# Rescheduling the last stage of a GNN and mixture-of-experts kernel: order of pairs, gate computation and row loads

## The diff under test

- **Gates unbroken.** route is no generator any more: each group's gates are computed in one go, at the turn of pairs 0, 6, 16 and 24 (AHEAD), on VectorE and on ScalarE.
- **Gates with fewer instructions.** The multiplications by head take one instruction with a fourth dimension in place of four. The layer norm's mean is folded into one instruction; its scale is applied before the sum over heads, its shift (summed over heads once, at the start) after it. The four scores are compared in three instructions, with differences of shifted columns, in place of 24. Without the chosen rows' part a group has 38 instructions in place of 64, with it 47 in place of 78. Eight more instructions stand ahead of group 0, among them a memset of u16 over all blocks.
- **Order of pairs.** VectorE and SyncE take the pairs as 0, 2, 1, 4, 3, ..., 48, 47: an odd pair's copy comes after the next even pair.
- **Loads freed of stores.** SyncE loads pair g + 9 as soon as pair g is mixed, ahead of the store of pair g, and no longer waits for a store to complete. VectorE waits for the store of pair g - 9 before it writes a slot of ring_x again, and GpSimd waits for the mixing of pair g - 9 only.
- **Chosen rows from pair 24 on** in place of 14: pairs 14, 16, 18, 20 and 22 load whole rows now, 1024 KB in place of 512 KB, and are mixed with four terms in place of two.

```diff
@@ schedule
-        AHEAD = (0, 6, 17)
-        ROUTE_STEPS = (3, 3, 3, 3)
-        chosen_rows = lambda g: g % 2 == 0 and g >= 14
+        AHEAD = (0, 6, 16, 24)
+        chosen_rows = lambda g: g % 2 == 0 and g >= 24
...
+        turns_of_pairs = [0] + [g + d for g in range(2, PAIRS, 2) for d in (0, -1)]
...
@@ gpsimd, before the indirect transfers of a pair
-                        pool.wait_ge(s_rout[r], 16 * (g // SLOTS))
+                        pool.wait_ge(s_step, steps_after[g - SLOTS])
@@ sync
-                for g in range(PAIRS):
+                for g in turns_of_pairs:
                     r = g % SLOTS
-                    sp.wait_ge(s_step, steps_until[g + 1])
+                    sp.wait_ge(s_step, steps_after[g])
+                    if g + SLOTS < PAIRS and not chosen_rows(g + SLOTS):
+                        load_rows(g + SLOTS)
                     if g < PAIRS - 1:
                         sp.dma_start(out[...], ring_x[:, r]).then_inc(s_rout[r], 16)
...
-                    if g >= 1 and g + SLOTS - 1 < PAIRS and not chosen_rows(g + SLOTS - 1):
-                        sp.wait_ge(s_rout[(g - 1) % SLOTS], 16 * ((g - 1) // SLOTS + 1))
-                        load_rows(g + SLOTS - 1)
@@ scalar
-                node_exps(0)
-                node_std(0)
-                gate_exps(0)
                 for g in range(PAIRS):
+                    for q, first in enumerate(AHEAD):
+                        if g == first:
+                            node_exps(q)
+                            node_std(q)
+                            gate_exps(q)
                     if g % 2:
                         diagonals(g)
-                    q = group_of(g) + 1
-                    if q < len(SPANS):
-                        for step, at in ((node_exps, 0), (node_std, 1), (gate_exps, 3)):
-                            if g == min(AHEAD[q - 1] + at, SPANS[q][0] - 1):
-                                step(q)
@@ vector, route(q)
-                    for j in range(NH):
-                        heads = slice(j * NE, (j + 1) * NE)
-                        nc.vector.tensor_tensor(sm[:, :, heads], rows_q[:, :, heads],
-                                                both[:, 0, sl, j:j + 1].broadcast_to([P, n, NE]), ALU.mult)
...
+                    nc.vector.tensor_tensor(by_head(sm[:, :, 0:HE]), by_head(rows_q[:, :, 0:HE]), per_head(both[:, 0, sl]), ALU.mult)
+                    link(nc.vector.tensor_tensor(by_head(a16), by_head(HG[:, sl, 0:HE]), per_head(both[:, 1, sl]), ALU.mult))
...
-                    for lo in range(NE):
-                        yield
-                        for hi in range(lo + 1, NE):
-                            link(nc.vector.tensor_tensor(beat, gt[:, :, lo:lo + 1], gt[:, :, hi:hi + 1], ALU.is_ge))
-                            link(nc.vector.tensor_tensor(wins[:, :, lo:lo + 1], wins[:, :, lo:lo + 1], beat, ALU.add))
-                            link(nc.vector.tensor_tensor(beat, gt[:, :, lo:lo + 1], gt[:, :, hi:hi + 1], ALU.is_lt))
-                            link(nc.vector.tensor_tensor(wins[:, :, hi:hi + 1], wins[:, :, hi:hi + 1], beat, ALU.add))
...
+                    for d, o in ((1, 1), (2, 6), (3, 11)):
+                        ins = nc.vector.tensor_tensor(u16_q[:, :, o:o + NE - d], gt[:, :, 0:NE - d], gt[:, :, d:NE], ALU.is_ge)
+                    link(ins)
+                    nc.vector.tensor_tensor(place, u16_q[:, :, 1:5], u16_q[:, :, 0:4], ALU.subtract)
+                    nc.vector.tensor_tensor(other, u16_q[:, :, 6:10], u16_q[:, :, 4:8], ALU.subtract)
+                    link(nc.vector.tensor_tensor(held, u16_q[:, :, 11:15], u16_q[:, :, 8:12], ALU.subtract))
...
@@ vector, the pairs
-                for g in range(PAIRS):
+                for g in turns_of_pairs:
                     r = g % SLOTS
...
+                    for q, first in enumerate(AHEAD):
+                        if g == first:
+                            route(q)
                     if g % 2:
                         dve.wait_ge(s_mix, g // 2 + 1)
+                        if g >= SLOTS:
+                            dve.wait_ge(s_rout[r], 16 * (g // SLOTS))
                         nc.vector.tensor_copy(flat2(ring_x[:, r]), ps[:, g // 2 % 4]).then_inc(s_step, 1)
```

More of the change, by code:

```diff
@@ L1457, in build @@
         chosen_number = lambda g: sum(chosen_rows(k) for k in range(g))
-        steps_until = [sum(1 if k % 2 else 2 * terms(k) for k in range(g)) for g in range(PAIRS + 1)]
+        turns_of_pairs = [0] + [g + d for g in range(2, PAIRS, 2) for d in (0, -1)]
+        assert sorted(turns_of_pairs) == list(range(PAIRS))
+        steps_after, steps_so_far = {}, 0
+        for g in turns_of_pairs:
+            steps_so_far += 1 if g % 2 else 2 * terms(g)
+            steps_after[g] = steps_so_far
         group_of = lambda g: sum(g >= g1 for _, g1 in SPANS)
@@ L1758, in gate_exps @@
                     act.wait_ge(s_rv, 2 * q + 2)
[L1759 removed]
+                    score = small[:, 1, sl, 2 * NE:3 * NE]
+                    nc.scalar.activation(score, score, ACT.Exp).then_inc(s_re, 1)
                 def diagonals(g):
@@ L1925, in _ @@
                 link(nc.vector.scalar_tensor_tensor(own, own, 0.2, own, ALU.mult, ALU.max))
+                link(nc.vector.tensor_scalar(row16[:, 1], row16[:, 3], 1.0 / NH, None, ALU.mult))
+                link(nc.vector.tensor_reduce(row16[:, 0, 0:NE], row16[:, 4].rearrange("p (h e) -> p e h", e=NE), AX.X, ALU.add))
+                link(nc.vector.tensor_scalar(row16[:, 0, 0:NE], row16[:, 0, 0:NE], 1.0 / NH, None, ALU.mult))
+                for x in range(NE):
+                    nc.vector.memset(row16[:, 0, NE + x:NE + x + 1], float(NE - 2 - x))
+                link(nc.vector.memset(u16, 0.0))
                 def route(q):
@@ L1951, in route @@
                     link(nc.vector.tensor_tensor(sm[:, :, HE:CH], sm[:, :, HE:CH], both[:, 1, sl], ALU.add))
                     link(nc.vector.tensor_scalar(em, sm[:, :, HE:CH], 1e-16, None, ALU.add))
[L1953 to L1957, removed]
+                    nc.vector.reciprocal(em, em)
@@ L1962, in route @@
-                    link(nc.vector.tensor_tensor(a16, t16, over(m[:, :, 1:2]), ALU.subtract))
+                    link(nc.vector.tensor_reduce(m[:, :, 1], t16, AX.X, ALU.add))
+                    link(nc.vector.scalar_tensor_tensor(a16, over(m[:, :, 1:2]), -1.0 / HE, t16, ALU.mult, ALU.add))
                     link(nc.vector.tensor_tensor(t16, a16, a16, ALU.mult))
@@ L1984, in route @@
+                    link(nc.vector.tensor_tensor(gt, gt, beta, ALU.add))
+                    place, lost, ex, other = (t16[:, :, j * NE:(j + 1) * NE] for j in range(4))
+                    held = a16[:, :, 0:NE]
                     link(nc.vector.tensor_reduce(m[:, :, 1], gt, AX.X, ALU.max))
-                    link(nc.vector.tensor_tensor(ex, gt, m[:, :, 1:2].broadcast_to([P, n, NE]), ALU.subtract))
+                    link(nc.vector.tensor_tensor(ex, gt, four(m[:, :, 1:2]), ALU.subtract))
@@ new lines, in route @@
+                    ends, mids = (lambda v: v[:, :, 0:NE:NE - 1]), (lambda v: v[:, :, 1:3])
+                    chosen = any(chosen_rows(g) for g in range(g0, g1))
+                    if chosen:
+                        link(nc.vector.scalar_tensor_tensor(other[:, :, 0:2], mids(lost), 1.0, ends(lost), ALU.add, ALU.mult))
+                        link(nc.vector.tensor_scalar(other[:, :, 1:2], other[:, :, 1:2], -1.0, float(NE - 1), ALU.mult, ALU.add))
+                        link(nc.vector.tensor_tensor(other[:, :, 0:2], other[:, :, 0:2],
+                                                     first_row[:, sl].unsqueeze(2).broadcast_to([P, n, 2]), ALU.add))
+                        link(nc.vector.tensor_copy(row_at[:, sl], other[:, :, 0:2]))
@@ L2037, in _ @@
                                 n += 1
-                    if q + 1 < len(SPANS) and g >= AHEAD[q]:
-                        at = g - AHEAD[q]
-                        last_turn = g == SPANS[q + 1][0] - 1
-                        for _ in range(12 if last_turn else ROUTE_STEPS[at] if at < len(ROUTE_STEPS) else 0):
-                            next(groups[q + 1], None)
         end_phase()
```

75 lines of the change are left out of this document (30 added, 45 removed).

## The program it belongs to

```python
agg = segment_sum(msg, dst) + b_gat                       # 16 values per node: 4 heads x 4 experts
scores = _layernorm(agg, ln_gamma, ln_beta).reshape(M, HEADS, NUM_EXPERTS).mean(1)
topk_s, topk_i = jax.lax.top_k(scores, TOP_K)             # 2 of 4 experts
w = jax.nn.softmax(topk_s, axis=-1)
for ei in range(NUM_EXPERTS):
    g = jnp.where(topk_i == ei, w, 0.0).sum(-1)
    hh = jax.nn.gelu(x @ W1[ei] + b1[ei], approximate=False)
    out = out + g[..., None] * (hh @ W2[ei] + b2[ei])
```

## Baseline

| | |
|---|---|
| median of 3 runs | 8293.42 us (8293.16 to 8294.1) |
| span of the profiled execution | 10757.3 us |
| PE / PEld busy in it | 2354.0 us (22%) / 1918.9 us (18%) |
| DVE / ACT busy in it | 3773.2 us (35%) / 1979.6 us (18%) |
| POOL busy in it | 6413.3 us (60%) |
| DMA over the span | 1573.35 MB, 146 GB/s |
| mean granted TensorE clock, core 0 | 0.705 |

### Its profile

How to read it: one execution, slowest core, us unless ns; L and a number is a source line. 1 busy time by engine, 2 the same in 40 slices (tenths; PEclk the granted TensorE clock), 3 DMA queues, 4 the chain that set the end, 5 groups by cost and what they waited for, 6 DMA issues and landing times.

```text
span 10757.3 us, 49102 instructions
## 1 busy us (share of the span) xinstructions
PE 2354.0 (22%) x10310; PEld 1918.9 (18%) x10310; DVE 3773.2 (35%) x7766; ACT 1979.6 (18%) x3186; POOL 6413.3 (60%) x6399
## 2 busy tenths in 40 slices
PE   1122000000300000000300000000635556665664
PEld 0111000000300000000300000000524445554553
DVE  4556655543333333332333333333501111111125
ACT  1111111111411111111311111111301111111112
POOL 4655666676477777776477777776473443333343
PEclk9999999998655555555655555555857677777787
DMA  4444555555555555555555555555621111111126
GB/s 134 158 158 167 174 180 179 177 197 169 177 192 187 187 187 187 187 187 170 168 193 187 187 188 187 187 187 178 198 49 44 35 32 45 45 43 40 45 72 182
DMA packets 589401, 1573.35 MB, mean 146 GB/s; under 512 B 137512, under 2 KB 378388, under 8 KB 550484
## 3 DMA queue, kind: packets, MB, share of 16 engines
q1 hardware_dynamic: 302196, 877.99, 22.6%
q0 software_dynamic: 285488, 678.64, 21.9%
q10 hardware_dynamic: 1584, 15.48, 0.4%
HBM read 810.67 MB, written 760.96 MB: 146 GB/s over the span
## 4 chain that ended last, share of the span: by engine, by line
DVE 14%; PE 13%; another core or an unknown queue 11%; issue 11%; POOL 1%; DMA 1%; ACT 1%; SPq 0%; DVEq 0%; POOLq 0%; ACTq 0%
DVE ps L1215 12%; PE ps L1642 6%; PE ps L1653 6%; POOL acc L1083 1%; PE ps L1690 1%; DMA onehot<-feature_table 0%; ACT work L1705 0%; DVE work L1244 0%; DVE acc L1254 0%; PE ps L1165 0%; DVE stats L1260 0%; ACT acc L1768 0%; DMA x_normed_t<-keep_within_node 0%; DVE acc L2031 0%
## 5 line engine op out<-in xcount | busy, mean ns | idle before, releaser
L1083 POOL DMA_INDIRECT acc<-feature_table,staged_indices x4608 | 4689.0, 1018 | 2148.5 <-issue 1596.4
L1215 DVE SCALAR_TENSOR_TENSOR ps<-ps,keep_within_node,acc 128x256 f32<-128x256 f32 x4692 | 2310.1, 492 | 3589.7 <-DVE ps L1215 1432.6
L1545 POOL DMA_INDIRECT acc<-attention_table,idx x1024 | 986.2, 963 | 1445.5 <-DVEq L1841 1134.9
L1003 ACT COPY acc<-ps 128x1024 f32<-128x1024 f32 x787 | 796.9, 1013 | 3782.4 <-DVE ps L1215 3280.5
L1127 PE MATMUL ps<-work,carry_from_partition 128*128 128x256 f32 x4 | 2.4, 714 | 4400.9 <-ACT work L1003 4400.9
L1642 PE MATMUL ps<-work 128*128 128x256 f32 x3136 | 801.8, 401 | 706.1 <-issue 519.5
L1800 DVE TENSOR_TENSOR acc<-ps,acc 128x512 f32<-128x512 f32 x196 | 135.6, 692 | 2177.8 <-DMA onehot<-feature_table 1022.1
L1653 PE MATMUL ps<-work,onehot 128*128 128x256 f32 x3136 | 763.0, 391 | 345.2 <-issue 331.1
L1127 PEld LDWEIGHTS ps<-work,carry_from_partition 128*128 128x128 f32 x4 | 1.0, 311 | 4401.8 <-ACT work L1003 4401.8
L1642 PEld LDWEIGHTS ps<-work 128*128 128x128 f32 x3136 | 627.9, 201 | 855.2 <-issue 572.3
L1705 ACT ACTIVATE work<-ps,eb_sb 128x256 f32<-128x256 f32 x784 | 307.7, 475 | 2200.3 <-remote 1161.6
(11 more groups left out here) (393 smaller groups left out, 3020.1 us busy)
## 6 DMA issues: line engine op xcount, KB each, us to landing
unning_features_of_edges<-acc SPq DMA_DIRECT2D x195, 2048.0 KB
unning_features_of_edges<-work SPq DMA_DIRECT2D x96, 2048.0 KB
acc<-feature_table,staged_indices POOLq DMA_INDIRECT x4608
expert_rows<-acc SPq DMA_DIRECT2D x196, 256.0 KB
onehot<-feature_table SPq DMA_DIRECT2D x147, 256.0 KB
feature_table<-acc SPq DMA_DIRECT2D x98, 256.0 KB
acc<-attention_table,idx POOLq DMA_INDIRECT x1024
work<-expert_rows SPq DMA_DIRECT2D x14, 1024.0 KB
```

What stands on the lines that cost most here:

```text
L1003: nc.scalar.copy(sums_out[slot][:, 4 * j:4 * j + w].rearrange("p c f -> p (c f)"), ps[:, b:b + 2].rearrange("p a f -> p (a f)")[:, 0:w * D ...
L1083: nc.gpsimd.indirect_dma_start(out=rows_in[r][:, k], out_offset=None, in_=table, in_offset=bass.IndirectOffsetOnAxis(ap=staged[:, r, k:k + ...
L1215: nc.vector.scalar_tensor_tensor(state[k % HELD], state[(k - 1) % HELD if k else before], keep1[:, c + k:c + k + 1], rows_in[r][:, k], ALU ...
L1545: nc.gpsimd.indirect_dma_start(out=rows[:, i % 2, c], out_offset=None, in_=gat_table, in_offset=bass.IndirectOffsetOnAxis(ap=idx[1][:, sta ...
```

## Measured

The kernel now needs 0.59% less time.

The changed kernel takes 8240.02 us (median of 4 runs, 8234.98 to 8248.03), the kernel before 8293.29 us (median of 4, 8284.57 to 8294.1). The ratio is 0.9941 with a 95% interval of 0.993 to 0.9953: 0.6% faster, about 49 us. The forecast was 8245 us, with 8215 to 8277 as its range.

The account below looks back on a forecast made before the run. DVE was taken to set the pace until group 3 ends (10626 us), then just-in-time DMA loads; 10626 + 66 + 17.5 - 3 = 10708 against 10757.3 us. That 49 us, less 1 for doubt, gave 8245 us, range 8215 to 8277.

Parts of the forecast that it names:

- that of group 0: First gates: slow 1.40 us links stay, 3.5 us of preamble added, pair 0 ends near 10523 us; saving 7 us.
- stretch A: 10467 to 10527 us, group 0's gates: DVE instructions start 1.40 us apart, tied to the small gathers of node rows.
- The lower bound: Group 0's gates as a chain at 0.25 us a link: 10 us, where the slow pace gave 36 us.
- Rival 4: Slow 1.40 us step spreads through groups 1 to 3 with freed loads: stage 65 us slower, 8360 us; chance 0.08.
- Groups 1 to 3: Gates of these groups on DVE, counted by instruction and scaled by columns: 15, 19.5 and 21.5 us, together 56 us.
- I put 8 us for all of them: Pairs up to group 3's end: DVE's remaining waits, those for the first odd pair after each group, 8 us in all.
- The rest: Behind group 3: 19.9 MB at 300 GB/s, 66 us, plus 17.5 us of tail less 3 us, ending at 10708 us.
- my third bound: TensorE behind group 3: 12 odd pairs at 5.4 us are 65 us, at 3.6 us 43.
- Stretch C: 10660 to 10745 us: 266 GB/s, engines about 82% busy, loads just in time because SP waits for a store's completion.
- Rival 1: DMA engines bound the stage from pair 0 on at 266 GB/s: gain 30 us, 8263 us; chance 0.20.
- Rival 2: Slow step gone, group 0 takes 15 us, DMA near 325 GB/s throughout: gain 75 us, 8218 us; chance 0.14.
- Rival 3: No change: DMA idle during unbroken gates, 45 us or more behind pair 0, eats the gain: 8280 to 8293; chance 0.10.

Follow-up runs that it names:

- the second profile: The kernel before, unchanged, profiled again: 8288.61 us, span 8286.9 us.
- the disturbed execution: The first profiled execution of the kernel before, unchanged, on which the prediction was built: span 10757.3 us.
- The run with direct rows: Changed kernel, node rows of groups 2 and 3 by one plain transfer each, not 64 gathers (other rows than the right ones): 8215.74 us, ratio 0.9911.

## Afterwards

### Why the prediction was right, and where not

The sign and the size are right (49 us by the ratio, 48 forecast), but that the size came out so close is luck. Up to the end of group 3 I forecast a gain of 32 us (10658.3 to 10626) and it is 18 (165.7 us behind the last expert result before, 147.5 after); behind it I forecast 17 us (99 to 82) and it is 30 (96.2 to 66.3). The two errors, 14 and 13 us, cancel, and three of the reasons are wrong: that of group 0, that of the chosen rows and that of the order of pairs.

*The profiled execution.* I took stretch A as the kernel's own. In the second profile group 0 steps at 0.25 us. Nor are the small gathers enough to cause a step of 1.40 us, as I had it: from 8119 to 8128 us of the second profile they fill 84.4% of the DMA engines' time, next to almost no loads, and group 2's comparisons (L1980 to L1983) run then at 0.25 us each. What made the step stays open. The lower bound that I had set aside, a chain at 0.25 us, is what happens: 12.1 us. The term was sized 7 us and is 3.9 us: 6.4 us by the shorter group (18.5 to 12.1), less 2.5 us for the eight instructions ahead of it, which I had at 3.5. Rival 4, built on the slow step, has no ground left: no group of the changed kernel has such a step.

*Groups 1 to 3.* 15, 19.5 and 21.5 us forecast; 13.9 (8053.76 to 8067.65), 18.8 and 20.5 us measured. The fourth dimension costs what the flat form costs: 0.65 us for 480 columns, against the 0.66 of the earlier trace rows.

*Pairs up to the end of group 3.* Here the step "I put 8 us for all of them" failed, the term for waits. I looked only for waits on odd copies and gave VectorE the pace. There are two waits of 7.3 and 21.0 us for node rows, 28 us, that I did not have, because in the disturbed execution all node rows had been asked for before pair 0 was mixed (the last at 10508.7 us, pair 0 at 10527.5). From the end of pair 0 (8043.1) to the end of group 3 (8171.0) are 128 us in place of 103. The run with direct rows shows that these waits are real cost: 24 us. About 11 us of them go with the shared row alone; that the other 13 are GpSimd's pace is a subtraction of runs, not a run of its own.

*The rest.* I took 82 us from the end of group 3 to the end of the kernel; it is 66.3 us (8171.0 to 8237.3). The mis-sized term is the DMA rate, 300 GB/s forecast and 396 measured from 8180 to 8220 us. The bytes were right: the DMA view from 8171 to 8237 us has 19.92 MB. But the chain that ended last goes through GpSimd, which my sum had only as a reason for a lower rate: 36 gathers without a pause are 46 us, and 19.9 MB at 396 GB/s are 50 us. Two bounds lie side by side; that freeing only one of them would give little is argued from this and was not run. TensorE, my third bound, took 3.6 to 3.7 us for most odd pairs and not 5.4.

*Freed loads.* Stretch C's reading, that loads arrive just in time because SyncE waits for stores, is what the runs bear out best: 23 us alone, 25 to 29 us when taken out. The rule of the Trainium skill (page "DMA: Bandwidth & Descriptors", section "Issuing engines are not separate DMA queues") would have made this nothing where the engines are full. The trace agrees with the rule and not with its use here: before, the engines ran at 280 to 285 GB/s and a share of 0.89 to 0.90 behind group 3, and at 396 GB/s and 1.04 when fed, so they were not full.

*Chosen rows from 24 on.* I booked this as a cost (2.6 MB and 1.4 us for five pairs). That step was wrong. Undone, it costs some 30 us, since pair 14 would wait for GpSimd to finish the node rows and group 2's gates, unbroken at pair 16, would wait with it (52.4 us). With the old spread gates it gives nothing. So it is not a saving of its own but a condition of the unbroken gates. Four runs with freed loads say it: with neither the ratio is 0.9972, with the later choice 0.9973, with the new gates and the new order 0.9978, and with all of it 0.9941. The gates are worth about 26 us beside the later choice and nothing without it. Shorter gates alone gave 10 us. What unbroken gates would give without being shorter wasn't tried.

*Order of pairs.* I expected the waits of 4 to 5 us for odd copies to go, and the time with them. They are shorter in the changed kernel, 3.3 us at most, but the time is not saved: without the new order they are back at 4.3 to 5.5 us behind groups 0 to 2, the node rows are then waited for that much less, and the total is the same. A wait that ends ahead of another wait on the same engine was priced as a gain.

*Signs.* Of the signs that I named, the unbroken groups, the short links, the copies, the load and store back to back and the rate behind group 3 came. Group 0 did not step at 1.4 us, and TensorE did not begin on pair 47 well after its load had landed: 15 us from issue to start leave about 1 us behind the 13.9 us of a transfer, an estimate from the median.

*Rivals 1 to 3.* Rival 1 (DMA as the bound at 266 GB/s) failed on its rate. Rival 2 (a gain of 75 us) had a better rate than it asked for, but its 20 us of earlier start were the disturbed execution's. Rival 3 asked for 45 us of idle DMA behind pair 0; the table by stage has 7 us idle from 8060 to 8080 us and 9 us from 8160 to 8180. It also has a loss I had not thought of: from 8100 to 8150 us the engines count as busy for 48 of 50 us and move 6.1 MB, which at 396 GB/s would be 15 us. Those are the node rows that share one row: in the run with a row of its own for every node the same 50 us have a share of 0.65 and 223 GB/s. The kernel before has the same loss, 87 to 91 GB/s at 0.93 to 0.95 from 8100 to 8140 us in its second profile, in the stretch where I had named VectorE alone as the limit.

### What to carry to other kernels

Follow the queue of every engine through the stage, GpSimd's above all: 98 gathers at 1.25 us or more each were still being given out 110 us into it, and a transfer's place in that queue set when two groups and five pairs could begin. A choice that looks like a cost in bytes can be what lets another part move; undo parts one at a time from the changed kernel as well as adding them one at a time to the old one, since the two disagree (30 us against none). A wait that is removed ahead of a longer one on the same engine can give nothing, as the order of pairs did here. And before a profile is trusted for a sum, its span is to be set against the times of ordinary runs: 1.30 times as long meant that one of the three stretches of my argument described something that does not happen.

### What the runs showed of the hardware

- Gathers whose 128 rows are all the same DRAM row take the DMA engines far longer than gathers of different rows: 50.4% of their time for 204 packets against 5.5% for 310, in the same 10 us of two kernels that differ in the row numbers alone. With nothing else in flight they took 86.3% at 10 GB/s. Other queues' transfers came late beside them: 73 GB/s were moved at a share of 0.92. That the address and not the number of bytes matters is shown; where in the memory the time goes is not.
- With loads that wait for no store, the 16 engines moved 396 GB/s over 40 us, loads, stores and gathers of 1 KB rows mixed, at a share of 1.04 to 1.05.
- GpSimd's usual pace in giving out gathers was 1.25 us (0.95 busy, 0.30 between) whether the engines were full (396 GB/s) or nearly idle (10 GB/s). Single ones took up to 3.0 us, and the 98 node rows took 130 us in all, 1.33 us each.
